# The far part of a position bias as column totals, and routing from half sums

## The chip, the cores and the metric

The kernel runs on one core of one Trainium2 chip. The metric is the device time of one execution in microseconds. A core has a matrix engine (TensorE, "PE" in the profile, its weight loads "PEld"), VectorE ("DVE"), ScalarE ("ACT"), GpSimd ("POOL") and SyncE ("SP"), which here issues most transfers. The engines run their own instruction streams and wait for each other on semaphores. SBUF is the memory on the chip, PSUM the eight banks into which TensorE writes.

## The reference, cut to what matters

Four batches of 512 tokens with 256 features pass through two layers. The first is an attention-free mixer with a local position bias, the second a mixture of two attention blocks followed by a feed-forward part in which two of eight experts are chosen per batch. The change touches two places of it:

```python
# first layer: S = 64, T = 512
mask = (abs(idx[:, None] - idx[None, :]) < S)
w = pos_bias * mask
ek = exp(k - max_k);  ew = exp(w - max_w)
num = einsum('tj,bjd->btd', ew, ek * v)
den = einsum('tj,bjd->btd', ew, ek)
y = sigmoid(q) * num / den
...
# second layer: two routings, each by the mean over the tokens
mha_probs = softmax(mean(n1, axis=1) @ mha_rw + mha_rb)
ffn_probs = softmax(mean(n2, axis=1) @ ffn_rw + ffn_rb)
```

Outside the band of 64 positions `w` is zero, so there `ew` is one number per target t, exp(-max_w[t]), whatever j is.

## The kernel before, in words

All matmuls are fp32. A batch b runs through `batch_row(b, before, after)`, which each engine has in a version of its own. b = 0 and b = 3 are written out, b = 1 and b = 2 are two rounds of a loop. The rows overlap: while batch b begins, the experts of batch b - 1 (`before`) are still to be chosen, loaded and computed, and near the end of b the q, k and v of b + 1 (`after`) are projected. The order on each engine is the order of its program; nothing reorders it but semaphores, and those that count links (`linked`, DVE_LINKS and the like) keep VectorE's own steps apart.

The work around the change, in TensorE's order: `turn_ek` turns `EK` (exp of k, tokens on partitions), `turn` turns the normalized second layer of the batch before into `n2T`. Then `weighted` (L1157) computes den from `EK` and num from `EKV` (ek times v). The output of one half (128 of the 256 features) is one PSUM bank of 512 targets, cut into three strips, 0 to 192, 192 to 320 and 320 to 512. For each strip two of the four tiles of 128 source positions are near, and get a matmul each with the weights `EWT` (L1160, L1161). The two other tiles are far as a whole. There all the weights of a target are equal, so GpSimd adds the two tiles beforehand (`far_sums`, L527, into `EK_far` and `EKV_far`) and a third matmul (L1163) multiplies the sum. After the first half of den comes the experts' route (`route_experts`, L1087), then the second half, num, and `expert_hidden` of expert 0 (four products with gelu on ScalarE). When `yT` is ready, the product with WO follows, three tiles of `expert_product`, the turn of the normalized result, the last tile of `expert_product`, and the eight products with W1.

ScalarE copies den out of PSUM (L650), exponentiates the route's logits and makes the gelus. VectorE adds up the half sums of the tokens and spreads them over 128 columns (`spread_sum`, L758, called by `sum_for_experts` for the experts and once in each row for the attention blocks), makes logits, softmax and the two best experts (`choose_experts`, L842), and then y: (q_exp + 1) times den (L881), its reciprocal (L882), num plus bv times den (L885), and the product (L886). GpSimd makes, after the far sums, two residuals (L542, L545). SP waits for `chosen`, reads the two indices and loads the weights of the experts, 512 KB each: EW1a, EW2a, EW1b, EW2b (`load_experts`, L402).

Of the kernel before, what the change touches and what calls it, by code (L numbers as in the profile page):

```python
# [41 lines left out]
STRIPS = ((0, 192, (0, 1), (2, 3)), (192, 320, (1, 2), (0, 3)), (320, 512, (2, 3), (0, 1)))  # L42
assert all(hi <= k * P - BAND + 1 or lo >= (k + 1) * P + BAND - 1 for lo, hi, _, far in STRIPS for k in far)
# [35 lines left out]
DVE_LINKS = 45  # L79
FRONT_LINKS = 10  # L80
CHOICE_LINKS = 8
# [17 lines left out]
def build(nc, x, ctx_in, g_xattn, g_ffn, wq, bq, wk, bk, wv, bv, wo, bo, pos_bias, gamma, beta, w1, b1,  # L99
# [3 lines left out]
    with stack:  # L103
# [34 lines left out]
        EWT = sb("EWT", [P, NT, T])  # L138
# [8 lines left out]
        COLS = sb("COLS", [P, NCOLS])  # L147
        neg_bq = sb("neg_bq", [P, ND])
# [8 lines left out]
        token_sum = sb("token_sum", [P, ND])  # L157
# [13 lines left out]
        sum_wide = at("sum_wide", rm, [P, ND, P])  # L171
# [18 lines left out]
        EK_far = at("EK_far", ra, [P, len(STRIPS), D])  # L190
        EKV_far = at("EKV_far", ra + 8192, [P, len(STRIPS), D])
# [61 lines left out]
        pos_copied = sem("pos_copied")  # L253
        vectors_turned = sem("vectors_turned")
# [33 lines left out]
        ek_far_made = count("ek_far_made", len(STRIPS))  # L288
        ekv_far_made = count("ekv_far_made", len(STRIPS))
        den_done = count("den_done", ND)  # L290
        num_done = count("num_done", ND)
        den_copied = count("den_copied", ND)
# [10 lines left out]
        sum_wide_made = count("sum_wide_made", 2)  # L303
# [65 lines left out]
        def shifted(j):  # L369

            n = KD * GROUP_SHIFT[j]
            return [(dst, src) for dst, src in ((slice(n, P), slice(0, P - n)), (slice(0, n), slice(P - n, P))) if dst.stop > dst.start]

# [130 lines left out]
        def _(pool):  # L504
# [22 lines left out]
            def far_sums(b):  # L527

                pool.wait_ge(v_done.sem, v_done.at(b, 2))
                pool.wait_ge(ek_copied.sem, ek_copied.at(b, 2))  # L530
                for f, (_, _, _, (i, j)) in enumerate(STRIPS):
                    nc.gpsimd.tensor_tensor(EK_far[:, f, :], EK[:, i, :], EK[:, j, :], ALU.add).then_inc(ek_far_made.sem, 1)
                pool.wait_ge(ekv_made.sem, ekv_made.at(b, 2))
                for f, (_, _, _, (i, j)) in enumerate(STRIPS):
                    nc.gpsimd.tensor_tensor(EKV_far[:, f, :], EKV[:, i, :], EKV[:, j, :], ALU.add).then_inc(ekv_far_made.sem, 1)

# [10 lines left out]
            def batch_row(b, after):  # L547
# [40 lines left out]
            far_sums(0)  # L588
# [7 lines left out]
        def _(act):  # L596
# [40 lines left out]
            def batch_row(b, before, after):  # L637
# [101 lines left out]
        def _(dve):  # L739
# [18 lines left out]
            def spread_sum(linked):  # L758

                linked(nc.vector.tensor_tensor(token_sum[:, :], half_sum[:, :, 0], half_sum[:, :, 1], ALU.add))  # L760
                for i in range(ND):
                    a = nc.vector.scalar_tensor_tensor(sum_wide[:, i, :], ones[:, :], token_sum[:, i:i + 1], ones[:, :], ALU.mult, ALU.mult)
                a.then_inc(sum_wide_made.sem, 1)

# [8 lines left out]

            def sum_for_experts(b):
                dve.wait_ge(actT_made.sem, actT_made.at(b, 6))
                spread_sum(make_linked(b, choice_link, [0]))
# [65 lines left out]
            def choose_experts(b):  # L842

                links = [1]
# [24 lines left out]
            def batch_row(b, before, after):  # L869
                links = [0]  # L870
                linked = make_linked(b, link, links)

                if before is not None:
                    sum_for_experts(before)
                    choose_experts(before)

                dve.wait_ge(xs_beta_made.sem, xs_beta_made.at(b, 1))
                for i in range(ND):
                    dve.wait_ge(den_copied.sem, den_copied.at(b, i + 1))
                    dve.wait_ge(q_exp_made.sem, q_exp_made.at(b, i + 1))  # L880
# [64 lines left out]
                dve.wait_ge(actT_made.sem, actT_made.at(b, 4))  # L945
                spread_sum(linked)
# [95 lines left out]

            for h in range(2):
                x_moments(0, h)
# [3 lines left out]
            nc.vector.tensor_copy(COLS[:, :], PS[:, 7, 0:NCOLS]).then_inc(vectors_copied, 1)  # L1048
# [7 lines left out]
            for n in range(NT):  # L1056
                dve.wait_ge(pos_turned, n + 1)
                nc.vector.tensor_copy(EWT[:, n, :], PS[:, 4 + n, :]).then_inc(pos_copied, 1)
# [9 lines left out]
            sum_for_experts(B - 1)  # L1068
# [6 lines left out]
        def _(pe):  # L1075
# [10 lines left out]

            def route_experts(b):  # L1087
                pe.wait_ge(actT_made.sem, actT_made.at(b, 6))
                pe.wait_ge(sum_wide_made.sem, sum_wide_made.at(b, 2))
                product(PS[:, 7, 0:E], lambda k: sum_wide[:, k, :], lambda k: FRW[:, k, :], ND).then_inc(route_done.sem, 1)  # L1090
# [64 lines left out]
            def batch_row(b, before, after):  # L1155

                def weighted(bank, near, far, far_made, i):  # L1157

                    for f, (lo, hi, (k, l), (m, _)) in enumerate(STRIPS):
                        pe.matmul(PS[:, bank, lo:hi], near[:, k, i * P:(i + 1) * P], EWT[:, k, lo:hi], start=True, stop=False)  # L1160
                        pe.matmul(PS[:, bank, lo:hi], near[:, l, i * P:(i + 1) * P], EWT[:, l, lo:hi], start=False, stop=False)  # L1161
                        pe.wait_ge(far_made.sem, far_made.at(b, f + 1))
                        a = pe.matmul(PS[:, bank, lo:hi], far[:, f, i * P:(i + 1) * P], EWT[:, m, lo:hi], start=False, stop=True)  # L1163
# [8 lines left out]
                for i in range(ND):  # L1172
# [129 lines left out]
                for s in range(-LEAD, LAST_STEP):  # L1302
# [33 lines left out]
                    if m == ROUTE_STEP:  # L1336

                        pe.wait_ge(sum_wide_made.sem, sum_wide_made.at(b, 1))
# [98 lines left out]
```

## Time and profile before

| | |
|---|---|
| median of 3 runs | 990.14 us (988.74 to 991.84) |
| the profiled execution | 987.86 us, span 986.1 us |
| PE busy | 907.9 us (92%), 4089 matmul records |
| DVE busy | 633.7 us (64%) |
| ACT busy | 417.5 us (42%) |
| POOL busy | 107.0 us (11%) |
| mean granted clock of TensorE | 0.979 |

The span runs from the first to the last instruction. One fp32 matmul leaves two records, and consecutive records overlap in their times, so a busy TensorE isn't TensorE at its peak. In the views by time a line gives start, duration, engine, line of the kernel, operation, output and inputs, how often, and in brackets the idle time of the engine just before, with what ended it. Times of the trace are from the start of the span.

### The profile page before, as it was taken

The numbers are of one execution on the slowest core, as the hardware profiler recorded it, in microseconds if no ns is written. First come the engines' busy times: TensorE is split into PE (matmuls) and PEld (weight loads), VectorE is DVE, ScalarE is ACT, GpSimd is POOL, SyncE is SP. The second block draws the span as 40 slices with busy tenths as digits, with TensorE's granted clock in tenths as the row PEclk, the third lists the DMA queues.
The fourth block names the chain that finished last, engine by engine and source line by source line (L and its number), as shares of the span: only waits on it lengthen the run. The fifth ranks groups of instructions, "written<-read, shape, count | busy, mean of one in ns | idle before, by whom it ended". The sixth has DMA issues, their size and how long they took to land.

```text
span 986.1 us, 12557 instructions
## 1 busy us (share of the span) xinstructions
PE 907.9 (92%) x4089; PEld 538.5 (55%) x4089; DVE 633.7 (64%) x1281; ACT 417.5 (42%) x789; POOL 107.0 (11%) x108
## 2 busy tenths in 40 slices
PE   5787889999999988999899999999999998999858
PEld 2646535544866544554675744554676754554425
DVE  4757678883753587885572569887383568887221
ACT  2110347766220345677322136667331125777320
POOL 6221000000420000000122100000032100000000
PEclk9989999999999999999999999999999999999969
DMA  8201386702110377740220069860220048770020
GB/s 278 54 0 23 64 117 79 104 28 86 50 37 1 64 101 102 85 83 2 87 86 1 11 107 117 101 99 3 86 86 1 1 94 113 97 87 2 1 85 22
DMA packets 43247, 65.19 MB, mean 66 GB/s; under 512 B 9734, under 2 KB 29100, under 8 KB 42924
## 3 DMA queue, kind: packets, MB, share of 16 engines
q1 hardware_dynamic: 41576, 63.81, 36.1%
q8 instruction: 35, 0.57, 0.2%
q10 hardware_dynamic: 1412, 0.53, 0.2%
q14 instruction: 32, 0.26, 0.1%
q0 software_dynamic: 192, 0.01, 0.0%
HBM read 25.99 MB, written 2.10 MB: 28 GB/s over the span
## 4 chain that ended last, share of the span: by engine, by line
PE 71%; DVE 10%; DMA 6%; issue 5%; ACT 4%; SPq 4%; DVEq 0%; POOL 0%; ACTq 0%
PE PS L1080 32%; PE PS L1297 11%; PE PS L1257 10%; PE PS L1273 10%; DMA QS<-max_rows 3%; SPq L434 3%; PE PS L1369 3%; DVE neg_max L961 2%; DMA KS<-k_parts 1%; ACT PROB L712 1%; PE PS L1350 1%; DMA WO<-in_L_xattn_wo 1%; PE PS L1122 1%; PE PS L1358 1%; DVE y_den L882 1%
## 5 line engine op out<-in xcount | busy, mean ns | idle before, releaser
L961 DVE TENSOR_REDUCE neg_max<-PS 128x1 f32<-128x512 f32 x512 | 321.7, 680 | 56.3 <-PE PS L1257 53.3
L712 ACT ACTIVATE PROB<-PS 128x512 f32<-128x512 f32 x512 | 272.5, 601 | 118.7 <-PE PS L1273 117.5
L1257 PE MATMUL PS<-KS,QS 96*128 96x512 f32 x384 | 176.9, 476 | 8.9 <-DMA KS<-k_parts 5.2
L1273 PE MATMUL PS<-QS,KS 98*128 98x512 f32 x384 | 153.5, 406 | 0.8 <-ACT PROB L712 0.8
L1297 PE MATMUL PS<-PROB,V 128*17 128x512 f32 x1024 | 135.5, 604 | 8.8 <-DMA QS<-max_rows 8.7
L1257 PEld LDWEIGHTS PS<-KS,QS 96*128 96x128 f32 x384 | 72.5, 191 | 107.6 <-DVE neg_max L961 76.6
L517 POOL TENSOR_TENSOR rstd<-var_eps,minus_half 128x2 f32<-128x2 f32 (+1 forms) x40 | 32.1, 804 | 679.3 <-DVE var_eps L792 679.3
L1273 PEld LDWEIGHTS PS<-QS,KS 98*128 98x128 f32 x384 | 73.1, 192 | 18.4 <-ACT PROB L712 8.8
L607 ACT ACTIVATE geluT<-PS 128x512 f32<-128x512 f32 x32 | 19.1, 597 | 109.8 <-PE PS L1080 109.8
L1080 PE MATMUL PS<-actT,W 128*128 128x512 f32 x128 | 58.8, 620 | 1.1 <-ACT actT L644 1.1
L1080 PE MATMUL PS<-W,hT 128*128 128x256 f32 x256 | 56.0, 379 | 0.9 <-DVE hT L904 0.9
L1257 PE MATMUL PS<-KS_lent,QS_lent 96*128 96x512 f32 x128 | 55.2, 431 | 0.0
L1080 PEld LDWEIGHTS PS<-W,hT 128*128 128x128 f32 x256 | 48.6, 190 | 9.6 <-issue 3.2
L1273 PE MATMUL PS<-QS_lent,KS_lent 98*128 98x512 f32 x128 | 50.5, 435 | 2.3 <-ACT PROB L712 2.3
L644 ACT ACTIVATE actT<-PS,COLS 128x256 f32<-128x256 f32 x32 | 16.7, 560 | 79.4 <-PE PS L1122 79.4
L1297 PEld LDWEIGHTS PS<-PROB,V 128*17 128x17 f32 x1024 | 17.7, 95 | 57.8 <-issue 34.2
L866 DVE SCALAR_TENSOR_TENSOR X<-PS,out_w,X 128x512 f32<-128x512 f32 x16 | 12.0, 750 | 53.3 <-PE PS L1080 53.3
L1080 PEld LDWEIGHTS PS<-actT,W 128*128 128x128 f32 x128 | 25.1, 199 | 32.7 <-issue 31.1
L1257 PEld LDWEIGHTS PS<-KS_lent,QS_lent 96*128 96x128 f32 x128 | 24.2, 189 | 31.8 <-DVE neg_max L961 27.2
L904 DVE TENSOR_SCALAR hT<-PS,COLS 128x512 f32<-128x512 f32 x16 | 12.0, 751 | 40.6 <-PE PS L1080 40.6
L1080 PE MATMUL PS<-n2T,EW1a 128*128 128x512 f32 x64 | 30.9, 640 | 6.5 <-DMA EW1a<-in_L_ffn_fw 6.5
L1273 PEld LDWEIGHTS PS<-QS_lent,KS_lent 98*128 98x128 f32 x128 | 22.7, 189 | 23.5 <-ACT PROB L712 19.3
(164 smaller groups left out, 1186.1 us busy)
## 6 DMA issues: line engine op xcount, KB each, us to landing
W<-in_L_xattn_w SPq DMA_DIRECT2D x8, 1024.0 KB, 7.4
QS<-q_parts SPq DMA_DIRECT2D x64, 128.0 KB, 4.7
KS<-k_parts SPq DMA_DIRECT2D x64, 128.0 KB, 4.9
QS<-q_parts SPq DMA_DIRECT2D x64, 64.0 KB, 2.3
KS<-k_parts SPq DMA_DIRECT2D x64, 64.0 KB, 2.3
QS_lent<-q_parts SPq DMA_DIRECT2D x32, 128.0 KB, 4.5
KS_lent<-k_parts SPq DMA_DIRECT2D x32, 128.0 KB, 4.7
x_in<-in_x SPq DMA_DIRECT2D x4, 512.0 KB, 3.5
```

Of the source, the lines that this page charges most:

```text
L434: sp.dma_start(dst.bitcast(F32), src.bitcast(F32)).then_inc(stacked[r % RING][tiles.stop - 1].sem, 16)
L517: nc.gpsimd.tensor_tensor(rstd[:, h, 0:w], var_eps[:, h, 0:w], minus_half[:, 0:w], ALU.pow).then_inc(done.sem, 1)
L607: act.activation(geluT[:, i, :], PS[:, 6 + i % 2, :], ACT.Gelu).then_inc(gelu_made.sem, 1)
L644: a = act.activation(dst[:, i, h * HW:(h + 1) * HW], PS[:, bank + h, i * HW:(i + 1) * HW], ACT.Identity, scale=col(scale, i), bias=col(bia ...
L712: act.activation(PROB[:, blk % 2, s % NJ, half, :], PS[:, SCORE_BANK + u % SCORE_BANKS, :], ACT.Exp, scale=KD ** -0.5).then_inc(exped.sem, 1)
L866: nc.vector.scalar_tensor_tensor(X12[:, rows, :], PS[:, 6 + i, :].rearrange("p (a d) -> p a d", a=2), out_w[:, e:e + 1], X12[:, rows, :], ...
L961: nc.vector.tensor_reduce(neg_max[:, g % 2, c:c + 1], PS[:, n % MAX_BANKS, :], AX.X, ALU.max, negate=True).then_inc(max_red.sem, 1)
L1080: a = pe.matmul(dst, lhs(k), rhs(k), start=(k == 0), stop=(k == n - 1))
L1257: pe.matmul(PS[:, n % MAX_BANKS, :], QS[slot][0:ROW_MAX, j, t * P:(t + 1) * P], KS[slot][0:ROW_MAX, j, :], start=True, stop=True).then_inc ...
L1273: pe.matmul(PS[:, SCORE_BANK + u % SCORE_BANKS, :], KS[slot][0:ROWS, j, st * P:(st + 1) * P], QS[slot][0:ROWS, j, :], start=True, stop=Tru ...
L1297: a = pe.matmul(PS[QUAD * j:QUAD * j + KD + 1, 6, :], V[:, st, HT * j + blk // 2, :], PROB[:, blk % 2, j, half, :], start=(st == 0), stop= ...
L1369: a = pe.matmul(PS[:, t, 0:D], ctxT[:, j, t * P:(t + 1) * P], MWO[:, j, :], start=(j == 0), stop=(j == NJ - 1))
```

## The change

Three things, and an order.

- The far part. Three extra columns of ones and zeros stand in front of each source tile's weights and behind the last (`EWS`, with pitch `NSUM + T`, set once by memsets). The matmuls of the two outer strips run over 195 columns instead of 192, and the three extra ones give column totals of `EK` (or `EKV`) over the tiles which are far for each strip. The middle strip goes to a bank of its own. VectorE adds two of the totals to one (`far_sums`) and then, for each strip, total times weight of the target plus what the matmul gave (`add_far`), which also takes den out of PSUM. GpSimd's sums, the third matmul per strip and ScalarE's copy of den are gone.
- The routes. Both take `half_sum` as TensorE's weights directly, each column spread over 128 by a step of zero, with two matmuls per feature half instead of one. `spread_sum` is gone.
- The order on TensorE: all of den, the route, all of num. Two tiles of `expert_product` of expert 0 move ahead of the wait for `yT`, and the other two stand after WO; none is left behind the turn. On VectorE the den part of `add_far` stands before `choose_experts`.

```diff
+NSUM = len(STRIPS)
+EDGE, MID = (0, 2), 1
+PITCH = NSUM + T
+SUM_COLS = {(0, 0): (0, 1), (1, 0): (1,), (2, 1): (2,), (3, 1): (0, 2)}
...
-        EWT = sb("EWT", [P, NT, T])
+        EWS = sb("EWS", [P, NT * PITCH + NSUM])
...
 # GpSimd
-            def far_sums(b):
...
-                    far_sums(after)
                     residuals(after, b)
 # ScalarE
-                for i in range(ND):
-                    act.wait_ge(den_done.sem, den_done.at(b, i + 1))
-                    act.activation(den[:, i, :], PS[:, i, :], ACT.Copy).then_inc(den_copied.sem, 1)
-                    if i == 0 and before is not None:
-                        choose_experts(before)
                 if before is not None:
+                    choose_experts(before)
                     gelus(before, 0, range(NF))
 # VectorE
+                def far_sums(n, i, bank):
+
+                    lead, trail = edge_sums(bank + i)
+                    linked(nc.vector.tensor_scalar(far_sum[:, n, i:i + 1], lead[:, 0:1], trail[:, 0:1], None, ALU.add))
+                    return trail[:, 2:3], far_sum[:, n, i:i + 1], lead[:, 1:2]
+
+                def add_far(sums, i, base, dst):
+
+                    for f, (lo, hi, _, (m, _)) in enumerate(STRIPS):
+                        a = nc.vector.scalar_tensor_tensor(dst[:, i, lo:hi], weights(m, lo, hi), sums[f],
+                                                           strip_out(base, f, i), ALU.mult, ALU.add)
+                    linked(a)
+
+                for i in range(ND):
+                    dve.wait_ge(den_done.sem, den_done.at(b, i + 1))
+                    sums = far_sums(0, i, DEN[0])
+                    if i == 0:
+                        dve.wait_ge(den_done.sem, den_done.at(b, ND + 1))
+                    add_far(sums, i, DEN, den)
                 if before is not None:
-                    sum_for_experts(before)
                     choose_experts(before)
...
-                    dve.wait_ge(den_copied.sem, den_copied.at(b, i + 1))
...
                     dve.wait_ge(num_done.sem, num_done.at(b, i + 1))
-                    linked(nc.vector.scalar_tensor_tensor(yT[:, i, :], den[:, i, :], col("bv", i), PS[:, 2 + i, :], ALU.mult, ALU.add))
+                    sums = far_sums(1, i, NUM[0])
+                    if i == 0:
+                        dve.wait_ge(num_done.sem, num_done.at(b, ND + 1))
+                    add_far(sums, i, NUM, yT)
+                    linked(nc.vector.scalar_tensor_tensor(yT[:, i, :], den[:, i, :], col("bv", i), yT[:, i, :], ALU.mult, ALU.add))
...
-                dve.wait_ge(actT_made.sem, actT_made.at(b, 4))
-                spread_sum(linked)
 # TensorE
+            def route_logits(dst, weights):
+
+                n = 2 * ND
+                return product(dst, lambda k: half_sum[:, k // 2, k % 2:k % 2 + 1].broadcast_to([P, P]), lambda k: weights[:, k // 2, :], n)
...
+                def weighted(base, near, f, i):
+
+                    lo, hi, tiles, _ = STRIPS[f]
+                    dst = strip_out(base, f, i)
+                    if f in EDGE:
+                        at0 = 0 if f == EDGE[0] else NSUM + STRIPS[EDGE[0]][1]
+                        dst = PS[:, base[0] + i, at0:at0 + hi - lo + NSUM]
+                    for n, k in enumerate(tiles):
+                        a = pe.matmul(dst, near[:, k, i * P:(i + 1) * P], weights(k, lo, hi, f), start=(n == 0), stop=(n == 1))
                     return a
...
+                def weighted_sums(base, near, done):
+
+                    for i in range(ND):
+                        for f in EDGE:
+                            a = weighted(base, near, f, i)
+                        a.then_inc(done.sem, 1)
+                    for i in range(ND):
+                        a = weighted(base, near, MID, i)
+                    a.then_inc(done.sem, 1)
...
-                for i in range(ND):
-                    weighted(i, EK, EK_far, ek_far_made, i).then_inc(den_done.sem, 1)
-                    if i == 0 and before is not None:
-                        route_experts(before)
+                weighted_sums(DEN, EK, den_done)
+                if before is not None:
+                    route_experts(before)
                 pe.wait_ge(ekv_made.sem, ekv_made.at(b, 2))
-                for i in range(ND):
-                    weighted(2 + i, EKV, EKV_far, ekv_far_made, i).then_inc(num_done.sem, 1)
+                weighted_sums(NUM, EKV, num_done)
                 if before is not None:
                     expert_hidden(before, 0, range(NF))
+                    expert_product(before, 0, range(2))
 
                 pe.wait_ge(y_made.sem, y_made.at(b, ND))
...
                 if before is not None:
-                    expert_product(before, 0, range(NT - 1))
+                    expert_product(before, 0, range(2, NT))
                 turn(b, 4, nat, (z_made, 1), turned)
-                if before is not None:
-                    expert_product(before, 0, range(NT - 1, NT))
```

## Rows read from the trace of the kernel before

**Rows 1.** Page, part 4: the chain that ended last, shares by engine

```profile
PE 71%; DVE 10%; DMA 6%; issue 5%; ACT 4%; SPq 4%; DVEq 0%; POOL 0%; ACTq 0%
```

**Rows 2.** Timeline at the start of b = 1, TensorE (start, us, engine, operation)

```profile
257.72 0.59 PE L1160 MATMUL PS<-EWT,EK 128*128 128x192 f32 x2
...
262.21 0.61 PE L1080 MATMUL PS<-FRW,sum_wide 128*128 128x8 f32 x4 [1.37 <-DVE sum_wide L762]
...
270.62 7.03 PE L1080 MATMUL PS<-n2T,EW1a 128*128 128x512 f32 x16
...
278.26 3.72 PE L1080 MATMUL PS<-WO,yT 128*128 128x256 f32 x16 [0.61 <-DVE yT L886]
...
289.69 10.56 PE L1080 MATMUL PS<-actT,W 128*128 128x512 f32 x24
```

**Rows 3.** Timeline of the same stretch, VectorE and SP's issue

```profile
257.52 1.28 DVE L840 TENSOR_TENSOR EKV<-PS,EK 128x512 f32<-128x512 f32 x2
...
260.64 1.51 DVE L762 SCALAR_TENSOR_TENSOR sum_wide<-ones,token_sum 128x128 f32<-128x128 f32 x2
...
262.85 0.17 DVE L769 SCALAR_TENSOR_TENSOR logits<-PS,FRB 128x8 f32<-128x8 f32 x1 [0.70 <-PE PS L1080]
...
265.01 1.68 DVE L852 TENSOR_TENSOR small<-top_p 128x1 f32<-128x1 f32 x1
...
266.20 0.41 SPq L407 DMA_DIRECT2D EW1a<-in_L_ffn_fw  x1
...
267.51 0.69 DVE L881 SCALAR_TENSOR_TENSOR y_den<-q_exp,den 128x512 f32<-128x512 f32 x1 [0.30 <-DVE out_w L854]
...
275.44 0.65 DVE L885 SCALAR_TENSOR_TENSOR yT<-den,COLS,PS 128x512 f32<-128x512 f32 x1
```

**Rows 4.** The tile EW1a: time from issue to landing, all batches

```profile
DMA to landing us min/median/max: 3.3/3.3/3.4
```

**Rows 5.** Timeline at the start of b = 0, TensorE

```profile
33.00 0.59 PE L1160 MATMUL PS<-EWT,EK 128*128 128x192 f32 x2 [0.74 <-ACT EK L634]
...
47.83 5.38 PE L1080 MATMUL PS<-WO,yT 128*128 128x256 f32 x16 [3.87 <-DVE yT L886]
...
59.10 3.78 PE L1080 MATMUL PS<-actT,W 128*128 128x512 f32 x4 [1.11 <-ACT actT L644]
```

**Rows 6.** Timeline at the starts of b = 2 and b = 3, TensorE

```profile
492.21 0.59 PE L1160 MATMUL PS<-EWT,EK 128*128 128x192 f32 x2 [2.49 <-issue]
...
522.98 7.56 PE L1080 MATMUL PS<-actT,W 128*128 128x512 f32 x17
...
718.58 0.59 PE L1160 MATMUL PS<-EWT,EK 128*128 128x192 f32 x2
...
750.21 14.00 PE L1080 MATMUL PS<-actT,W 128*128 128x512 f32 x32
```

**Rows 7.** Chain in order of time: one den matmul of 192 columns, one of 128

```profile
499.38 0.33 PE PS L1163 x2
...
500.68 0.22 PE PS L1160 x2
```

**Rows 8.** Timeline: pairs of scalar_tensor_tensor of 256 and of 128 columns

```profile
315.32 0.88 DVE L924 SCALAR_TENSOR_TENSOR nat<-nat,mean_var,gated_gamma_row 128x256 f32<-128x256 f32 x2 [0.82 <-POOL rstd L517]
...
942.02 0.61 DVE L762 SCALAR_TENSOR_TENSOR sum_wide<-ones,token_sum 128x128 f32<-128x128 f32 x2
```

**Rows 9.** Timeline of the last stage, the first expert of b = 3

```profile
950.27 9.84 PE L1080 MATMUL PS<-n2T,EW1a 128*128 128x512 f32 x16 [6.49 <-DMA EW1a<-in_L_ffn_fw]
...
960.80 7.17 PE L1080 MATMUL PS<-EW2a,geluT 128*128 128x256 f32 x32 [0.69 <-ACT geluT L607]
```

**Rows 10.** Timeline at the start of b = 1, GpSimd

```profile
257.81 2.10 POOL L532 TENSOR_TENSOR EK_far<-EK 128x256 f32<-128x256 f32 x3 [2.17 <-ACT EK L634]
...
264.32 2.36 POOL L545 TENSOR_TENSOR res<-emb,bo_row 128x1024 f32<-128x1024 f32 x1
```

**Rows 11.** Windows: stretch, us, busy of PE, PEld, DVE, ACT, POOL, granted clock, DMA

```profile
48.00:50.00 2.00, 2.00 (x5) 1.64 (x6) 0.00 (x0) 0.00 (x0) 0.00 (x0) 0.50 0.00 0
```

More of the change, by code:

```diff
@@ L77 @@
 NCOLS = sum(n for _, n in VECTORS)
-DVE_LINKS = 45
+DVE_LINKS = 52
 FRONT_LINKS = 10
-CHOICE_LINKS = 8
+CHOICE_LINKS = 7
 POOL_LINKS = 1
@@ L146, in build @@
         ones = sb("ones", [P, P])
-        COLS = sb("COLS", [P, NCOLS])
-        neg_bq = sb("neg_bq", [P, ND])
+        COLS = sb("COLS", [P, NCOLS + ND])
+        neg_bq = COLS[:, NCOLS:NCOLS + ND]
         gates = sb("gates", [P, 2])
@@ L287, in build @@
         ekv_made = count("ekv_made", 2)
[L288 to L292, printed above, removed]
+        den_done = count("den_done", ND + 1)
+        num_done = count("num_done", ND + 1)
         y_made = count("y_made", ND)
@@ L372, in shifted, with weights, edge_sums, strip_out @@
             return [(dst, src) for dst, src in ((slice(n, P), slice(0, P - n)), (slice(0, n), slice(P - n, P))) if dst.stop > dst.start]
+        def weights(k, lo, hi, n=None):
+            at0 = k * PITCH + NSUM
+            return EWS[:, at0 + lo - (NSUM if n == EDGE[0] else 0):at0 + hi + (NSUM if n == EDGE[1] else 0)]
+        def edge_sums(bank):
+            return PS[:, bank, 0:NSUM], PS[:, bank, 2 * NSUM + 384 - NSUM:2 * NSUM + 384]
+        def strip_out(base, f, i):
+            bank, mid = base
+            lo, hi = STRIPS[f][0:2]
+            if f == MID:
+                return PS[:, mid, i * (hi - lo):(i + 1) * (hi - lo)]
+            at0 = NSUM if f == EDGE[0] else NSUM + STRIPS[EDGE[0]][1]
+            return PS[:, bank + i, at0:at0 + hi - lo]
+        DEN, NUM = (0, 3), (4, 2)
         def col(name, i):
@@ L525, in wide @@
                 return v[:, :].rearrange("p (a d) -> p a d", a=1).broadcast_to([P, NT, D])
-            def far_sums(b):
[L529 to L535, printed above, removed]
             def residuals(b, before):
@@ L842, in choose_experts @@
             def choose_experts(b):
-                links = [1]
+                links = [0]
                 linked = make_linked(b, choice_link, links)
@@ L1041, in batch_row @@
                 assert links[0] == DVE_LINKS, links[0]
+            for (k, after), cols in SUM_COLS.items():
+                for c in range(NSUM):
+                    at0 = (k + after) * PITCH + c
+                    nc.vector.memset(EWS[:, at0:at0 + 1], 1.0 if c in cols else 0.0).then_inc(sum_cols_made, 1)
             for h in range(2):
@@ L1057, in _ @@
                 dve.wait_ge(pos_turned, n + 1)
-                nc.vector.tensor_copy(EWT[:, n, :], PS[:, 4 + n, :]).then_inc(pos_copied, 1)
+                nc.vector.tensor_copy(weights(n, 0, T), PS[:, 4 + n, :]).then_inc(pos_copied, 1)
             for n in range(2):
@@ L1085, in tile_out @@
                 return PS[:, bank + t // 2, (t % 2) * D:(t % 2) * D + D]
+            def route_logits(dst, weights):
+                n = 2 * ND
+                return product(dst, lambda k: half_sum[:, k // 2, k % 2:k % 2 + 1].broadcast_to([P, P]), lambda k: weights[:, k // 2, :], n)
             def route_experts(b):
                 pe.wait_ge(actT_made.sem, actT_made.at(b, 6))
-                pe.wait_ge(sum_wide_made.sem, sum_wide_made.at(b, 2))
-                product(PS[:, 7, 0:E], lambda k: sum_wide[:, k, :], lambda k: FRW[:, k, :], ND).then_inc(route_done.sem, 1)
+                route_logits(PS[:, 7, 0:E], FRW).then_inc(route_done.sem, 1)
             def expert_hidden(b, e, tiles):
@@ L1155, in batch_row @@
             def batch_row(b, before, after):
[L1157 to L1163, printed above, removed]
-                    return a
@@ new lines, in weighted_sums @@
+                def weighted_sums(base, near, done):
[6 more added lines that the diff above has]
+                    a.then_inc(done.sem, 1)
+                pe.wait_ge(ek_copied.sem, ek_copied.at(b, 2))
+                if before is None:
+                    pe.wait_ge(sum_cols_made, len(SUM_COLS) * NSUM)
@@ L1336, in batch_row @@
                     if m == ROUTE_STEP:
-                        pe.wait_ge(sum_wide_made.sem, sum_wide_made.at(b, 1))
-                        product(PS[:, ROUTE_BANK, 0:M], lambda k: sum_wide[:, k, :], lambda k: RW[:, k, :], ND).then_inc(route_done.sem, 1)
+                        route_logits(PS[:, ROUTE_BANK, 0:M], RW).then_inc(route_done.sem, 1)
                     if i == 0 and 2 <= g <= HT:
```

19 lines of the change are left out of this document (3 added, 16 removed).

## Prediction

> **What bounds the kernel now.** I read the chain of waits first: TensorE carries most of the span [rows 1]. That alone would say that every matmul column taken out is time won, so the next view is the timeline of the stretch that the change touches, at the start of each batch. The numbers below are for b = 1, the other batches by their differences.
>
> TensorE starts the den matmuls at 257.72 and W1 at 289.69; 31.97 us lie between [rows 2]. It is not busy throughout: it waits 1.37 for the route's `sum_wide` and 0.61 for `yT`. Beside it runs a second chain of nearly the same length [rows 3]: VectorE makes `sum_wide` (ready 262.15), logits at 262.85, the choice of experts, SP's issue of EW1a at 266.20, its landing 3.3 to 3.4 later [rows 4], so 269.6, one microsecond before TensorE wants it at 270.62. From out_w VectorE goes on to `y_den` (267.51), two reciprocals, `yT` from 275.44 and the end at 278.2, when WO starts. So the boundary is a race of three (matmuls, expert weights, VectorE's y), now level within about 1 us. At b = 0 there are no experts and VectorE alone decides: matmuls start at 33.00, WO waits 3.87 for `yT` and starts at 47.83, W1 at 59.10 [rows 5]. At b = 2 and b = 3 the stretch from first den matmul to W1 is 30.77 and 31.63 [rows 6]. The rest of a batch, scoring above all, is untouched and only shifts.
>
> **Removed from TensorE.** A 192-column product takes 0.33, a 128-column one 0.22 (two records each) [rows 7]. den and num now cost four times (6 x 0.33 + 3 x 0.22) = 10.5 us a batch. After: four times (4 x 0.335, for 195 columns, + 2 x 0.22) = 7.1. So 3.4 us less a batch, 13.6 in all, if nothing else waits. No row has an operand that starts three columns into a row; matmuls of this type follow the column count wherever I look, so I take no extra, with 0 to 0.3 us a batch as bounds.
>
> **Removed elsewhere.** GpSimd's six sums, ScalarE's two den copies, VectorE's `spread_sum`. The sums ran beside TensorE. `spread_sum` at the experts' route was on the chain, ready at 262.15 at b = 1. At the first routing it runs in VectorE's slack, so I take 0 for it.
>
> **Added to the routes.** Half sums go straight to TensorE: eight records in place of four. Four take 0.61 [rows 2], so about 0.5 us more per route. At the end of the kernel this replaces the pair of `sum_wide` writes (0.61 [rows 8]) and runs at half clock: even. In the first routing it falls among matmuls that feed VectorE: 0 to 0.5 a batch, taken 0 because the stage later waits on transfers.
>
> **Added to VectorE.** Per half of den or num one tiny tensor_scalar and three scalar_tensor_tensor of 192, 128, 192 columns, one input in SBUF and one in PSUM. Such a form does not occur; two of 128 columns take 0.61 and two of 256 take 0.88, both all SBUF [rows 8]. That is about 1 ns a column and 0.13 fixed when back to back: 1.05 for the three, plus 0.2 for the tiny one and the links, 1.25 in all. Bounds: 0.95, if a PSUM input costs nothing beyond the `yT` rate (0.65 for 512 [rows 3]), and 1.7, if each of the three stands alone at some 0.4. Five microseconds a batch on the engine that is one of the three in the race.
>
> **Added waits and their queue.** The den adds stand before `choose_experts` in VectorE's program, and each waits for the middle strips, which TensorE computes last. Queued behind them are logits, the choice, the transfers of EW1 and EW2 on SP, and behind these TensorE's `expert_hidden`. The route also moves behind all den matmuls. Working b = 1 on from 257.72: den is done at 261.3; adds 262.35 and 263.6; the route is done at 262.4, so logits are at 263.6 against 262.85, 0.75 later. All up to the issue shifts by that: issue 266.95, landing 270.35. TensorE, now faster, ends num at 265.9 and stands for 4.4 us in front of `expert_hidden`. Here the saved columns go: they turn into waiting, and the experts start no earlier than before (270.35 against 270.62).
>
> **Experts before WO.** `expert_product` of tiles 0 and 1 now stands between `expert_hidden` and WO. Hidden takes 7.03, then ScalarE's last gelu holds TensorE 0.7 [rows 9], then 16 records take about 3.5: 281.6. VectorE's y: `y_den` at 267.51 + 0.75 less a stall (next), two reciprocals as before (7.93), then 2 x 2.6 where 2.8 stood: 279.9 to 281.4. So WO starts at 281.6, by TensorE. From WO's first matmul to W1 it takes 11.27 at b = 0, where WO ran 5.38 instead of 3.72 on a low clock; take the 1.66 off and it is 9.6. The work that used to fill the gap at the turn has moved forward. W1 at 291.2 against 289.69: **+1.5**. The same 33.5 us from den to W1 give **+2.7** at b = 2 and **+1.9** at b = 3.
>
> **A stall that goes, and one that may come.** VectorE's all-SBUF operations stretch while GpSimd works: the 1-column tensor_tensor L852 takes 1.68 and ends at 266.69, GpSimd's L545 ends at 266.68 [rows 10]. With its sums gone GpSimd's two residual adds (2.4 each) run about 4.3 us earlier, over by 262.4, and L852 is free: y comes 1.5 earlier, the 279.9 above. In exchange they now lie beside the den adds. The row nearest in form, `EKV` with a PSUM and an SBUF input, takes 1.28 for two of 512 columns while GpSimd's L532 runs beside it from 257.81 [rows 3, 10], no more than `yT` (0.65 for one) with GpSimd idle, so I count nothing; if the adds were held until 262.4, add 1.1 us to each of three batches.
> The Trainium skill (SBUF — State Buffer, SBUF: two separate sides) says that VectorE and GpSimd share one pair of ports as an exclusive lock, which a VectorE operation needs with two SBUF inputs or in a two-port mode. By that the adds, with one SBUF input, are never held and the sum stays; by the view that any VectorE work is held it would be 3.3 us more.
>
> **b = 0.** Den done 36.55, adds 38.85, two `y_den` and reciprocals (7.93) 46.8, num part 5.2, so y at 52.0 against 47.8: +4.2. WO then runs wholly on the low clock, 0 to 1.4 us more for its second half, taken 0.5. **+4.7**, nothing hides it.
>
> **The clock.** After the 3.87 us of waiting at b = 0 the granted clock fell to 0.50 (1.2 of 2.4 GHz) [rows 11], and WO lost 1.66; in the last stage hidden takes 9.84 instead of 7.03 after a wait of 6.49 [rows 9], 2.8 lost. The new wait of 4.4 us before `expert_hidden` is longer than the first of these, so I take the mean, **2.2 at each of b = 1, 2, 3**, and it passes through, since WO is set by TensorE there.
> The Trainium skill (TensorE: Matmul & The Clock Gate, What's actually happening) has the half rate as the resting state which activity lifts. By that rule the shortened matmuls can cost more than they save; the rows decide the price.
>
> **Sum.** 4.7 + 1.5 + 2.7 + 1.9 + 3 x 2.2 = 17.4 us. The profiled execution took 987.9 us (span 986.1), 2.3 under the median of the runs, 990.1. It becomes 1005; on the median, 1007.
>
> **Rivals.**
> (1) The columns come through: faster. Place: TensorE between num and `expert_hidden`. For it: TensorE holds most of the chain [rows 1]. Price: 3.4 less 0.5 for the route plus the waits for `sum_wide` and `yT` that go, about 4 us in each of three batches, with b = 0 still 4.7 worse: 983. It decides when EW1a lands before num ends, so the issue would have to be before 262.6. Against it: even now the issue is at 266.20.
> (2) The clock stays up: the waits are 4.4 us, and at b = 2 a pause of 2.5 before the den matmuls left them at full rate (0.59 for the pair) [rows 6]. Then 17.4 - 6.6 = 10.8: 1001.
> (3) The small operations cost more. With adds at 1.7, and held by GpSimd: 2 x 0.45 + 1.1 us more before each of three choices, and four times 0.45 at b = 0, 8 us: 1015.
> (4) Rival 1 at two boundaries, mine at the third and at b = 0: 4.1 + 4.7 - 8 = 0.8, so 991.
>
> **How the numbers follow.** My own case 0.50 (1002 to 1012), rival 2 0.20 (996 to 1002), rival 3 0.10, rival 4 0.08, rival 1 0.12. Within 0.3% (a measurement of this kernel can tell about that from no change) is 0.08, faster 0.12, slower 0.80. A range from 991 to 1013 leaves out rival 1 and most of rival 3: some 2 in 10.
>
> **What would show it.** In the profile after: 7.1 us of den and num matmuls a batch; a wait of TensorE on the transfer of EW1a of about 4 us in each of three batches where there is none now; granted clock 0.5 behind it; logits 0.75 later from the first den matmul; L852 short; b = 0 with y at about 52. The prediction is wrong if EW1a is issued earlier than 8.5 us after the first den matmul, or if a sum from den to W1 comes out under 31 us.

## The result and the profile after

The changed kernel takes 1005.8 us (996.72 to 1008.24, 5 runs) against 990.14 (986.72 to 993.26, 5 runs) before: ratio 1.014, 95% interval 1.011 to 1.0169. The profiled execution took 1008.24 with a span of 1006.5, against 987.86 and 986.1.

The page after, part 1 and part 4 (busy time of TensorE; the chain by engine):

```profile
PE 907.5 (90%) x4025; PEld 534.5 (53%) x4025; DVE 637.8 (63%) x1333; ACT 412.7 (41%) x781; POOL 90.2 (9%) x84
...
PE 76%; DVE 9%; DMA 6%; issue 4%; ACT 3%; SPq 1%; DVEq 0%; ACTq 0%
```

TensorE runs 64 matmul records fewer (4089 before) and is busy for the same time (907.9 before), in a longer span. The view of waits, TensorE, says where it now stands:

```profile
PE PS L1093 <- DMA EW1a<-in_L_ffn_fw: 20.2, 4, 6.5
PE PS L1093 <- DVE yT L898: 12.3, 1, 12.3
```

Before, the wait for EW1a occurred once, 6.5 us in the last stage; now it occurs four times. Here is the timeline of b = 1, TensorE, to lay beside [rows 2]:

```profile
263.81 3.80 PE L1182 MATMUL PS<-EWS,EK 128*128 128x195 f32 x24
267.45 0.96 PE L1093 MATMUL PS<-FRW,half_sum 128*128 128x8 f32 x8
268.26 3.78 PE L1182 MATMUL PS<-EWS,EKV 128*128 128x195 f32 x24
276.79 8.58 PE L1093 MATMUL PS<-n2T,EW1a 128*128 128x512 f32 x16 [4.75 <-DMA EW1a<-in_L_ffn_fw]
286.06 3.72 PE L1093 MATMUL PS<-EW2a,geluT 128*128 128x256 f32 x16 [0.69 <-ACT geluT L613]
289.62 3.62 PE L1093 MATMUL PS<-WO,yT 128*128 128x256 f32 x16
...
299.34 1.12 PE L1093 MATMUL PS<-actT,W 128*128 128x512 f32 x2 [1.19 <-ACT actT L650]
```

den takes 3.64 us from its start to the route's, num 3.78 to its end. TensorE is through with them early, waits 4.75 for the expert's weights, and then needs 8.58 us for the hidden layer instead of 7.03. The windows view shows why (columns as in [rows 11], the last one GB/s; the clock is a mean over the stretch of its two levels, 1.00 for 2.4 GHz and 0.50 for 1.2 GHz):

```profile
274.00:276.00 2.00, 0.00 (x0) 0.00 (x0) 2.00 (x1) 0.00 (x0) 0.00 (x0) 1.00 0.81 244
276.00:278.00 2.00, 1.21 (x2) 0.70 (x3) 1.97 (x3) 0.00 (x0) 0.00 (x0) 0.58 0.99 303
278.00:280.00 2.00, 2.00 (x4) 0.79 (x3) 2.00 (x1) 0.00 (x0) 0.00 (x0) 0.56 1.04 382
280.00:282.00 2.00, 2.00 (x6) 0.95 (x5) 1.97 (x5) 0.62 (x2) 0.00 (x0) 1.00 0.35 124
```

What holds the weights back is on VectorE and SP, timeline of the same stretch, against [rows 3] (`L873` is `add_far`, `L867` is `far_sums`):

```profile
267.65 0.42 DVE L873 SCALAR_TENSOR_TENSOR den<-EWS,PS 128x192 f32<-128x192 f32 x1 [1.99 <-PE PS L1182]
267.99 0.34 DVE L873 SCALAR_TENSOR_TENSOR den<-EWS,far_sum,PS 128x128 f32<-128x128 f32 x1
268.25 0.41 DVE L873 SCALAR_TENSOR_TENSOR den<-EWS,PS 128x192 f32<-128x192 f32 x1
268.79 0.22 DVE L867 TENSOR_SCALAR far_sum<-PS 128x1 f32<-128x1 f32 x1
...
270.21 0.17 DVE L764 SCALAR_TENSOR_TENSOR logits<-PS,FRB 128x8 f32<-128x8 f32 x1 [0.16 <-DVE den L873]
...
272.08 0.14 DVE L843 TENSOR_TENSOR small<-top_p 128x1 f32<-128x1 f32 x1
...
272.98 0.69 DVE L889 SCALAR_TENSOR_TENSOR y_den<-q_exp,den 128x512 f32<-128x512 f32 x1 [0.23 <-DVE out_w L845]
```

```profile
273.27 0.41 SPq L425 DMA_DIRECT2D EW1a<-in_L_ffn_fw  x1
```

Measured from the first den matmul, the logits stand at 6.40 us (5.13 before), the issue at 9.46 (8.48), the hidden layer at 12.98 (12.90), W1 at 35.53 (31.97).

At b = 0, where no experts stand in between, TensorE waits for VectorE's y, against [rows 5]:

```profile
52.75 6.24 PE L1093 MATMUL PS<-WO,yT 128*128 128x256 f32 x16 [12.26 <-DVE yT L898]
```

WO starts 19.59 after the first den matmul (14.83 before).

One measure serves for all that follows: the time from a batch's first den matmul to its first W1 matmul. The scoring stage is the time from the first matmul into PS from KS and QS to the first one on CN, summed over the batches; no kernel here changes it, except that the routing in it takes half sums in every kernel but the one before (eight records in 0.95 us instead of four in 0.50). Both come from the timelines, in us, one profiled execution each:

| kernel | median, runs | ratio to before, 95% | den to W1: b = 0, 1, 2, 3 | sum | scoring |
|---|---|---|---|---|---|
| before | 990.14, 5 | | 26.1, 32.0, 30.8, 31.6 | 120.5 | 519.2 |
| the change | 1005.8, 5 | 1.011 to 1.017 | 31.9, 35.5, 37.1, 34.9 | 139.4 | 521.0 |
| e9, the change again | 1007.7, 4 | 1.010 to 1.021 | 31.9, 36.4, 37.0, 36.0 | 141.4 | 521.3 |
| e4, route alone | 990.1, 10 | 0.998 to 1.006 | 27.5, 31.9, 31.3, 31.5 | 122.2 | 521.0 |
| e1, choice first | 994.9, 10 | 1.002 to 1.009 | 32.0, 32.6, 34.3, 32.8 | 131.6 | 514.2 |
| e11, e1 again | 994.5, 10 | 1.003 to 1.010 | 31.7, 32.6, 34.2, 31.9 | 130.4 | 517.4 |
| e2, order back | 996.8, 10 | 1.006 to 1.015 | 31.7, 34.0, 36.0, 33.6 | 135.2 | 520.7 |
| e3, adds twice | 1013.6, 4 | 1.017 to 1.034 | 35.2, 39.0, 38.0, 37.5 | 149.7 | 515.3 |
| e5, gaps filled | 1004.9, 4 | 1.010 to 1.019 | 29.2, 34.2, 35.8, 33.5 | 132.6 | 525.6 |
| e10, e5 again | 1002.5, 10 | 1.010 to 1.017 | 31.0, 34.0, 33.9, 33.6 | 132.6 | 517.3 |
| e6, both e1 and e2 | 1001.3, 4 | 1.009 to 1.018 | 31.9, 35.8, 38.7, 35.2 | 141.6 | 511.8 |
| e7, outer adds first | 993.8, 10 | 1.002 to 1.007 | 29.5, 31.6, 33.1, 31.3 | 125.5 | 522.6 |
| e8, e7 and b = 0 filled | 995.7, 7 | 1.003 to 1.012 | 28.2, 33.2, 33.1, 31.2 | 125.7 | 519.0 |

Each ratio is to runs of the kernel before on the same chip, whose medians were 988.4 (e1 to e4), 989.1 (e5 to e8) and 988.8 (e9 to e11).

Take both sums from the span and 343.9 to 346.4 us are left in all thirteen profiles: where the profiled executions differ, they differ in these two stretches. The medians follow den to W1 only roughly. Against before, den to W1 grows by up to 9 us more than the median (e6), or by up to 4 less (e5). So how a batch changes is read from its stretch, and a few us of a median prove little about it.

### The profile page after: what moved, and what is told of

The parts are those of the page before. It is cut to its first block, busy times and chain, and to the rows that moved or that the text cites. A ratio compares the mean times of both kernels' runs of the same rounds, so it can differ in the third digit from the quotient of the medians.

```text
span 1006.5 us, 12452 instructions
## 1 busy us (share of the span) xinstructions
PE 907.5 (90%) x4025; PEld 534.5 (53%) x4025; DVE 637.8 (63%) x1333; ACT 412.7 (41%) x781; POOL 90.2 (9%) x84
## 4 chain that ended last, share of the span: by engine, by line
PE 76%; DVE 9%; DMA 6%; issue 4%; ACT 3%; SPq 1%; DVEq 0%; ACTq 0%
PE PS L1093 35%; PE PS L1325 11%; PE PS L1285 11%; PE PS L1301 10%; DVE neg_max L971 4%; DMA QS<-max_rows 3%; PE PS L1396 3%; PE PS L1182 2%; DMA EW1a<-in_L_ffn_fw 1%; PE PS L1377 1%; PE PS L1139 1%; DMA WO<-in_L_xattn_wo 1%; ACT PROB L714 1%; PE PS L1274 1%; ACT actT L650 1%
## 5 line engine op out<-in xcount | busy, mean ns | idle before, releaser
L1093 PE MATMUL PS<-n2T,EW1a 128*128 128x512 f32 x64 | 35.4, 716 | 20.2 <-DMA EW1a<-in_L_ffn_fw 20.2
L1285 PEld LDWEIGHTS PS<-KS_lent,QS_lent 96*128 96x128 f32 x128 | 24.2, 189 | 31.9 <-DVE neg_max L971 26.4
L1301 PEld LDWEIGHTS PS<-QS_lent,KS_lent 98*128 98x128 f32 x128 | 22.7, 189 | 23.5 <-ACT PROB L714 19.3
```

What stands on the lines that cost most here:

```text
L1093: a = pe.matmul(dst, lhs(k), rhs(k), start=(k == 0), stop=(k == n - 1))
L1285: pe.matmul(PS[:, n % MAX_BANKS, :], QS[slot][0:ROW_MAX, j, t * P:(t + 1) * P], KS[slot][0:ROW_MAX, j, :], start=True, stop=True).then_inc ...
L1301: pe.matmul(PS[:, SCORE_BANK + u % SCORE_BANKS, :], KS[slot][0:ROWS, j, st * P:(st + 1) * P], QS[slot][0:ROWS, j, :], start=True, stop=Tru ...
```

## The experiments

My theory: the saved columns end as TensorE's waiting for EW1a, because the adds stand ahead of the choice; what makes the kernel slower is that wait's low clock, the lost cover behind WO, and the adds themselves at b = 0. The rivals: the eight-record route is to blame; the adds are dearer than they look; the columns are still worth something.

**e1: the choice ahead of the adds.**

```diff
+                if before is not None:
+                    choose_experts(before)
                 for i in range(ND):
                     dve.wait_ge(den_done.sem, den_done.at(b, i + 1))
...
-                if before is not None:
-                    choose_experts(before)
```

On TensorE the route moves between the outer and the middle strips of den.

> The changed kernel with the choice of experts ahead of the den adds on VectorE, and the route behind the outer strips of den instead of behind all of den. My theory (the loss at b = 1 to 3 comes from the late choice: late issue of EW1a, TensorE idle 4.3 to 4.75 us, low clock behind it): logits about 2.75 us earlier, the wait on EW1a falls from 4.75 to about 2, the clock stays at 1.00 behind it, WO starts when y is ready, about 3.7 us earlier in each of three batches: 994 to 997. Rival (VectorE's y with its 5 us of added operations sets WO, the choice does not matter): y is where it was, so no change, 1005. b = 0 stays 5.8 us longer under both.

Timeline of e1, TensorE, b = 1 and, in the last line, b = 3:

```profile
263.83 2.91 PE L1182 MATMUL PS<-EWS,EK 128*128 128x195 f32 x16
...
274.13 7.13 PE L1093 MATMUL PS<-n2T,EW1a 128*128 128x512 f32 x16 [2.08 <-DMA EW1a<-in_L_ffn_fw]
...
286.56 3.72 PE L1093 MATMUL PS<-WO,yT 128*128 128x256 f32 x16 [0.89 <-DVE yT L898]
...
733.25 8.83 PE L1093 MATMUL PS<-n2T,EW1a 128*128 128x512 f32 x16 [1.93 <-DMA EW1a<-in_L_ffn_fw]
```

994.86 us. The logits come 2.67 earlier, the wait for EW1a falls from 4.75 to 2.08, and at b = 1 and 2 the hidden layer stays at full rate and y sets WO. At b = 3 the clock fell all the same, behind a wait of 1.93: the hidden layer took 8.83 and TensorE set WO. In e11 it stayed up in all three batches. Of the 15.7 us lost, about 11 hang on the place of two pieces of work in their engines' queues, with the same arithmetic (9 to 13, by which runs of before and of the change are set against e1 and e11). No run has one of the two moves without the other. The trace of the change has the route's end 4.60 after the first den matmul; with the choice moved and the route left there, the logits could come at about that time instead of 6.40 (an estimate), so most of the 2.67 is VectorE's order. e11, the same kernel again, gave 994.45, inside its expectation:

> The kernel of e1 once more. Theory A (spread): den to W1 32.0, 32.6, 34.3, 32.8 again, time 992 to 998, and scoring stages that differ from e1's 514 in sum by some us. Rival (each kernel has its own): 514 again within 2 us, time within 1.5 of 994.9.

**e2: the experts' product back behind WO.**

```diff
                     expert_hidden(before, 0, range(NF))
-                    expert_product(before, 0, range(2))
...
-                    expert_product(before, 0, range(2, NT))
+                    expert_product(before, 0, range(NT - 1))
```

The last tile goes behind the turn, as before.

> The changed kernel with expert_product in the old order: three tiles behind WO, one behind the turn. My theory: WO then waits for yT only, at b = 1 it starts at about 286.3 instead of 289.6, but 11.4 instead of 9.7 us lie between WO and W1, so 1.6 us come back in each of three batches: 1000 to 1002. Rival (the new order is what costs, the wait for EW1a would have been hidden otherwise): 8 to 10 us come back, 996. Rival (the order is neutral, all passes through): 1005.

Timeline of e2, the same stretch:

```profile
273.71 9.41 PE L1093 MATMUL PS<-n2T,EW1a 128*128 128x512 f32 x16 [4.70 <-DMA EW1a<-in_L_ffn_fw]
283.30 3.72 PE L1093 MATMUL PS<-WO,yT 128*128 128x256 f32 x16 [0.17 <-DVE yT L898]
...
294.74 1.55 PE L1093 MATMUL PS<-actT,W 128*128 128x512 f32 x3
```

WO starts 22.5 us after den instead of 25.8, and from WO to W1 it takes 11.44 instead of 9.72: a net 1.6 at b = 1, 1.1 and 1.3 at b = 2 and 3, with the same wait of 4.70. The gain per batch is as priced. The median, 996.8, is below the 1000 to 1002 expected and is the rival's figure, though not by its mechanism, for the wait stands in all three batches (4.70, 4.76 and 4.30). The 4 us don't explain it and the rest stays open; the profiled execution, 1003.0, was one of the longest of the ten, which go from 993.6 to 1004.0.

**e6: both.**

> The kernel of e1 (choice ahead of the adds) with the experts' product at its old places, behind WO. In e2 the old order was worth 1.6 us at b = 1, 1.1 and 1.3 at b = 2 and 3, because with the late choice TensorE set the start of WO. Theory A (a race of three): with the early choice y sets the start of WO (wait of 0.89), so two product tiles ahead of WO lie in time that is lost anyway; taking them out leaves WO at y, 22.7 after the first den matmul, and gives WO to W1 back its old 11.4 instead of 9.8: 34.1 against 32.6, so +1.5 in each of three batches, 994.9 + 4.6 = 999.5. Rival: the two edits add up as their gains did alone: 994.9 - 4 = 991.

Timeline of e6, b = 1:

```profile
270.52 7.13 PE L1093 MATMUL PS<-n2T,EW1a 128*128 128x512 f32 x16 [2.04 <-DMA EW1a<-in_L_ffn_fw]
282.98 5.37 PE L1093 MATMUL PS<-WO,yT 128*128 128x256 f32 x16 [5.33 <-DVE yT L898]
```

1001.3: two edits that each gain lose 6.5 us to e1 when put together (10.0 from den to W1). With the weights early y is last, WO starts at 22.7 in both, and TensorE stands for 5.33 us with the product queued behind WO. That the loss is 3.3 at b = 1 and not the 1.5 expected is the clock: WO takes 5.37 instead of 3.72. So the same reorder is right or wrong by which of the three arrives last.

**e3: every add done twice.** The second one writes the same values over the first.

```diff
+                    for again in range(2):
+                        for f, (lo, hi, _, (m, _)) in enumerate(STRIPS):
```

> The changed kernel with every add_far done twice (same values written again). It adds about 1.05 us in four places of each batch. My theory (at b = 0 all four are on the path, at b = 1 to 3 only the two of den, which stand ahead of the choice): 4.2 + 3 x 2.1 = 10.5 us, 1016. Rival (VectorE's y sets WO in every batch): 4 x 4.2 = 17 us, 1022. Rival (the adds are hidden): 1006.

Timeline of e3, b = 1, VectorE:

```profile
269.06 0.42 DVE L874 SCALAR_TENSOR_TENSOR den<-EWS,PS 128x192 f32<-128x192 f32 x1 [1.99 <-PE PS L1183]
...
271.24 0.22 DVE L867 TENSOR_SCALAR far_sum<-PS 128x1 f32<-128x1 f32 x1
...
273.71 0.17 DVE L764 SCALAR_TENSOR_TENSOR logits<-PS,FRB 128x8 f32<-128x8 f32 x1 [0.16 <-DVE den L874]
```

Two sets of three take 2.18 to the next `far_sum`, one takes 1.14: 1.04 a set. den to W1 grows by 10.3 in sum, the median by 7.8. At b = 0 WO comes 4.17 later, four sets of 1.04: there each add passes through whole. At b = 1 the wait for EW1a becomes 7.01, two sets more, and the hidden layer takes 9.80. At 1013.6 it is nearer to the 1016 of my theory than to either rival (1006, 1022). A set of three costs what I priced (1.05); with the tiny one the half costs 1.4, between my 1.25 and the 1.7 of the dear-adds rival.

**e4: the route alone**, half sums straight to TensorE in the kernel before, `spread_sum` gone.

```diff
-                product(PS[:, 7, 0:E], lambda k: sum_wide[:, k, :], lambda k: FRW[:, k, :], ND).then_inc(route_done.sem, 1)
+                route_logits(PS[:, 7, 0:E], FRW).then_inc(route_done.sem, 1)
```

> The kernel before with the half sums fed to both routes directly, nothing else changed. My theory: TensorE's wait for sum_wide goes, but four more records come and VectorE is then held by GpSimd's residual adds in the choice anyway: 0 to 1 us less a batch, 988 to 991. Rival (spread_sum was fully on the chain, 1.5 us and more in each of three batches): 984 to 986.

No difference from before (0.998 to 1.0062). Of the 1.7 us more from den to W1, 1.4 are at b = 0, where WO took 6.61 instead of 5.38 behind the same wait (3.86 and 3.87). At b = 1 the logits come 3.93 us after the first den matmul instead of 5.13, yet the issue stays at 8.38 (8.48 before). Timeline of e4, VectorE and GpSimd:

```profile
264.10 1.61 DVE L837 TENSOR_SCALAR eprob<-eprob,small 128x8 f32<-128x8 f32 x1
...
266.34 1.68 DVE L840 TENSOR_TENSOR small<-top_p 128x1 f32<-128x1 f32 x1
```

```profile
263.33 2.35 POOL L541 TENSOR_TENSOR xs<-x_in,gated_beta_row 128x1024 f32<-128x1024 f32 x1
265.65 2.35 POOL L544 TENSOR_TENSOR res<-emb,bo_row 128x1024 f32<-128x1024 f32 x1
```

Two tiny operations end when GpSimd's two do (265.7 and 268.0); in the changed kernel, with GpSimd idle, the same operations take 0.23 and 0.14. So the earlier logits only bring `eprob` under GpSimd's first residual add, and the route is not what slows the change.

**e5 and e10: TensorE's gaps filled** with matmuls that nobody reads.

```diff
                 weighted_sums(NUM, EKV, num_done)
+                for _ in range(12 if before is None else 5):
+                    pe.matmul(PS[:, 6, :], ident[:, :], weights(0, 0, T), start=True, stop=True)
```

> The changed kernel with matmuls of 512 columns whose result nobody reads put behind the num matmuls: twelve at b = 0, five in each later batch (about 4.3 us of them). They do no part of the computation. Theory A: TensorE has about 4.7 us to spare there, so the extra matmuls cost nothing, and because the engine stays busy the clock stays at full rate: the wait for EW1a shrinks from 4.7 to some 0.4, hidden goes back from 8.6 to 7.0, W1 comes 1.5 earlier at b = 1, 2, 3; at b = 0 sixteen WO records take 3.7 instead of 6.24, 2.5 earlier. 1006 - 7 = 999. Rival: TensorE's columns still count, each filling costs its length: 1006 + 15 = 1020. Second rival: the clock falls for another reason than the wait, and the time stays at 1006.

> The kernel of e5 once more (unread matmuls in TensorE's gaps, no part of the computation). In e5 the stretches from den to W1 came out 6.7 us shorter in sum than in the changed kernel, as expected, but the median only 1 us. Theory A (spread of the scoring stage): the stretches repeat (29.2, 34.2, 35.8, 33.5), and the median falls to 998 to 1001, since 1005 was a series with long scoring stages. Rival: something that comes with the filling gives the time back in the scoring stage: again 1003 to 1006, and its stages from the first KS/QS matmul to the first CN matmul add up to 524 us or more, against 521 in the changed kernel.

Timeline of e5, b = 1:

```profile
268.89 4.46 PE L1204 MATMUL PS<-EWS,ident 128*128 128x512 f32 x10
273.91 7.13 PE L1093 MATMUL PS<-n2T,EW1a 128*128 128x512 f32 x16 [0.56 <-DMA EW1a<-in_L_ffn_fw]
```

4.46 us of matmul are added in front of the hidden layer, W1 comes 1.35 earlier, and the hidden layer is back at 7.13. At this place 3.4 us of columns are worth nothing, shown from the other side: more of them cost nothing either. In sum den to W1 is 132.6 in both profiles, 6.7 less, as expected; the medians fall by only 1 to 5 (1004.9 and 1002.5 against 1005.8 and 1007.7). The expected 999 was missed in both. In e5's profile the scoring stage gave back 4.6 us, in e10's none (517.3), so the profiles show no fixed price of the filling. But e10's profiled execution, 997.1, is 5.3 under its median, and e5, e10 and e8 are the only kernels whose median rose by more over before than den to W1 did (by 3.7, 1.6 and 1.5). Whether the filling costs something elsewhere stays open.

**e9: the change once more.**

> The changed kernel once more, word for word, as the yardstick for e10 and e11 on the same chip. Between the first W1 of a batch and the den matmuls of the next nothing was edited in any kernel, yet that part of the scoring stage took 128 to 134 us at b = 1 and 2 in the profiles. Theory A: that is the spread of transfers in a stage where the 16 DMA engines are nearly full, and the same kernel shows it from execution to execution. Then this one gives 1002 to 1008, den to W1 31.9, 35.5, 37.1 and 34.9 again within 0.2, and scoring stages that differ by up to 5 us from the first profile of the same kernel. Rival: every kernel has its own scoring stage, and the stages come out as before: 133.5, 129.3, 130.4, 127.8 within 1 us.

Its scoring stages of the four batches were 131.7, 128.7, 133.3 and 127.7 us against 133.5, 129.3, 130.4 and 127.8: up to 2.8 apart in the same kernel. e5 and e10 differ by 8.3 in the sum. Differences of a few us in that stage therefore prove nothing. den to W1 didn't repeat within 0.2 as I had written: b = 1 and b = 3 took 0.9 and 1.2 more (at b = 2 the longer hidden layer was offset by a den at full rate), and the timeline of e9 shows the cause, its hidden layer ran on the low clock for longer (b = 1, 2, 3 of e9):

```profile
274.37 9.48 PE L1093 MATMUL PS<-n2T,EW1a 128*128 128x512 f32 x16 [4.74 <-DMA EW1a<-in_L_ffn_fw]
...
508.56 10.15 PE L1093 MATMUL PS<-n2T,EW1a 128*128 128x512 f32 x16 [4.64 <-DMA EW1a<-in_L_ffn_fw]
...
745.21 9.59 PE L1093 MATMUL PS<-n2T,EW1a 128*128 128x512 f32 x16 [4.45 <-DMA EW1a<-in_L_ffn_fw]
```

**e7 and e8: a better version of the change.** e7 is e1 with the adds of den split (its 991 was missed, as was the 988.5 of e8): the outer strips while VectorE waits for the route, the middle ones behind the choice. e8 also fills b = 0 as e5 does.

```diff
+                den_sums = []
+                for i in range(ND):
+                    dve.wait_ge(den_done.sem, den_done.at(b, i + 1))
+                    den_sums.append(far_sums(0, i, DEN[0]))
+                    add_far(den_sums[i], i, DEN, den, EDGE)
+                if before is not None:
+                    choose_experts(before)
+                dve.wait_ge(den_done.sem, den_done.at(b, ND + 1))
+                for i in range(ND):
+                    add_far(den_sums[i], i, DEN, den, (MID,))
```

> The kernel of e1 with VectorE's adds on den split: those of the two outer strips in the 2.66 us in which VectorE waits for the route, the middle ones behind the choice. Theory A: y comes 1.0 to 1.7 earlier; at b = 1, 2, 3 WO gains only the 0.89 that it waits for y, the rest is held by TensorE; at b = 0 up to 0.9. Together 3 to 3.6 us: 991. Rival: the adds push the logits back by more than they save (they end behind the route): 0 to +1.5 a batch, 995 to 999.

> e7 and the twelve unread matmuls at b = 0 alone, which are no part of the computation. Theory A: WO at b = 0 takes 3.7 instead of 6.24, the rest as e7: 2.5 less than e7, 988.5, which is level with the kernel before. Rival: TensorE is not what stands between y and W1 at b = 0, and nothing moves against e7.

Timeline of e7, b = 1:

```profile
283.18 3.62 PE L1097 MATMUL PS<-WO,yT 128*128 128x256 f32 x16
```

The wait for y before WO is gone, b = 1 and b = 3 are level with the kernel before in e7, and b = 0 gains 2.5 on e1. In sum that is 5 to 6 us less than e1, but the median (993.8) moved by 1: again more in the stretch than in the whole. In e8 the filling works at b = 0 (WO 3.72 instead of 5.52), and the median shows no gain; its b = 1 is 1.6 above e7's, since there a wait of 2.22 for EW1a was enough to bring the hidden layer to 8.82, where e1 stayed at 7.13 behind 2.08 and e7 behind 2.28, at the same batch. Neither beats the kernel before: 1.0045 (1.002 to 1.007) and 1.0073 (1.003 to 1.0117). What remains against it is b = 0 (2.1 to 3.4) and b = 2 (2.3).

## Why the prediction was right

The sign, the size (1007 forecast, 1005.8 measured) and the mechanism hold. The profiled span grew by 20.4 us, of which 18.9 lie between den and W1, where I had put 17.4. By batch I had 4.7, 3.7, 4.9 and 4.1, and it came to 5.8, 3.6, 6.3 and 3.2. That the median came within 1.2 us is in part luck: two batches were too small in my sum and one too large, e9 has 20.9 in the same stretch, and the median itself rose by 15.7 in one series and by 19.0 in the other.

**Columns.** 7.1 us a batch forecast, 3.64 for den and 3.78 for num measured. The three-column offset costs nothing visible. e5 shows that they are worth nothing here.

**Adds.** 1.25 a half forecast; 1.14 from the first add to the next `far_sum`, plus 0.26 for that one: 1.4. That, and a start 3.84 after den instead of 3.58, put the logits at 6.40 instead of 5.88: 1.27 later than before where I had 0.75. My upper bound of 1.7 did not follow from its words: three adds at 0.4 and 0.2 for the tiny one are 1.4, so rival 3 was priced too high.

**The stall.** L852 went (1.68 to 0.14): from the logits to `y_den` it is 2.77 us instead of 4.66. The issue doesn't wait for that line, but `eprob`'s normalisation ahead of it went from 0.52 to 0.23, so part of the later logits came back: I had the issue at 9.23, it is at 9.46. The wait for EW1a is 4.75, 4.70 and 4.30 (4.4 forecast).

**The lock.** I counted nothing for adds beside GpSimd. GpSimd's L553 runs over the first den adds at 267.65:

```profile
266.09 2.34 POOL L553 TENSOR_TENSOR res<-emb,bo_row 128x1024 f32<-128x1024 f32 x1
```

They take 0.42, 0.34 and 0.41, the same as in the stretch of b = 0 where GpSimd is idle. That part of rival 3 falls. My sentence that all-SBUF operations stretch beside GpSimd was too wide: in e4 the reciprocal of one column, at 263.90 under L541, took 0.16, no more than with GpSimd idle.
The Trainium skill (SBUF — State Buffer, SBUF: two separate sides) has the shared ports locked only for a VectorE operation with two SBUF inputs or in a two-port mode. The trace agrees with it: the adds, with one input in PSUM, run free, and e4's `small`, with two inputs in SBUF, takes 1.68 and ends with GpSimd's operation. `eprob`, a tensor_scalar, is held as well (1.61); that it runs in a two-port mode no row shows.

**Experts before WO.** WO by TensorE at 23.9 after den plus the clock's 2.2 forecast, 25.8 measured; y at 22.2 forecast, 22.5 measured; WO to W1 9.6 and 9.72.

**b = 0.** This term was too small: 4.7 forecast, 5.8 measured. y came 4.8 later than before and not 4.2 (adds start 3.9 after den, I had 3.55, and 5.37 for the num part instead of 5.2), and from WO to W1 another 1.0 went, not 0.5. WO took 6.24 instead of 5.38. It did not run wholly on the low clock, as I had written: the granted clock is 0.50 from 50 to 56, 0.53 from 56 to 58 and 1.00 from 58 to 60, so its last records ran at the full rate again.

**The clock.** 2.2 per gap forecast; 1.55, 1.50 and 1.53 lost in the profiled run, 2.45, 3.12 and 2.56 in e9. What I had not counted is den itself at b = 2:

```profile
497.81 5.47 PE L1182 MATMUL PS<-EWS,EK 128*128 128x195 f32 x24 [2.48 <-issue]
```

Behind the pause of 2.48 the clock was down in the changed kernel, and 24 records took 5.47 instead of 3.79, 1.7 of the 6.3 lost at b = 2. Rival 2 (clock stays up) falls: it fell in each of the three gaps. Rivals 1 and 4 (columns come through) fall with the waits for EW1a, which stand in all three batches, and with e5.

**The part I left even.** The scoring stage gave +1.8 in this profile; e9 against the first shows 2.8 for one batch of the same kernel, so no cause is to be sought in it.

## What to carry to other kernels

Where several chains end within a microsecond of each other, work out the arrival time of each, and where the saved work stood in front of a wait, count the saving at nothing. When work is moved to another engine, look at what stands behind it in that engine's queue: here the choice of experts, whose transfer decided the batch, was worth about 11 us by its place, together with that of the route on TensorE. An order that hides a gap is right for one order of arrivals only, so price reorders together and not one by one.

## What the runs showed of the hardware

- The same pause of 2.2 to 2.7 us before den at b = 2 left the granted clock up in four of thirteen profiles and brought it down in nine, the same kernel (the change and e9) among both: 24 records in 5.47 or in 3.79 us. A short wait can do it too: at b = 3 one of 1.93 was followed by a hidden layer of 8.83 in e1, one of 2.10 by 7.13 in e11, the same kernel. At b = 0 a wait of 1.95 behind the filling left WO at 3.72 in e5, and one of 1.96 left it at 5.41 in e10.
- In the window 274:276 above TensorE is idle and the granted clock is still 1.00; it is down in the next two windows (0.58 and 0.56), in which matmuls run again from 276.79 on, and is 1.00 again in the window after them. The loss thus falls on the work behind the wait, and behind much the same wait (4.3 to 4.8) it varies from 1.5 to 3.1 us in the change and e9.
- Time won on VectorE can be lost again beside GpSimd: in e4 1.2 us of earlier logits met an `eprob` that took 1.61 us where it takes 0.23 with GpSimd idle.
- Eight route records that read the half sums with a stride of zero take 0.96 us, four from `sum_wide` 0.61: 0.35 more, less than the 0.5 taken.
